# A gated message stage on one Trainium2 core: the gate's bias goes into PSUM by ScalarE copies, bank by bank, with the stage's queues reordered

## The diff under test

TensorE no longer writes the bias into `pg`. ScalarE copies b2, which now lies on all 128 partitions, into one PSUM bank after it has read the gates out of that bank (fill), and TensorE's second layer adds onto it; gates, fill and the waits between them go bank by bank, two tiles each. The order of the steps changes on two engines: ScalarE runs turn (gates and fill of both banks) of group s, hidden of s+2 and upper of s, and VectorE runs message of s, add of s-2, lower of s and the one-hots of s, where it ran lower and one-hots of s-1, add of s-2 and message of s. The preparation of b2 in three bf16 parts on VectorE goes away, the clearing of the sums moves from GpSimd to VectorE, and TensorE makes two matmuls of zeros at the start of the stage, one for each bank.

```diff
--- before.py
+++ after.py
@@ -1260,13 +1260,9 @@
         W1 = sb("W1", [2 * AT, D], F32)
         W2 = sb("W2", [128, 2, D], F32)
         b1 = sb("b1", [128, 2], F32)
-        b2f = sb("b2f", [3, D], F32)
-        b2r = sb("b2r", [3, D], F32)
-        b2h = sb("b2h", [3, D], BF16)
-        b2p = sb("b2p", [3, 2, D], BF16)
-        eye3 = sb("eye3", [3, 3], F32)
-        ones = sb("ones", [3, ET], BF16)
+        b2 = sb("b2", [ET, 1, D], F32)
         iota = sb("iota", [ET, ET], I16)
+        none = sb("none", [3, BANK], BF16)
         edge = tab["edge"]
         slots = sb("slots", [ET, NT], U32)
         slot = sb("slot", [ET, 2, EG], U32)
@@ -1284,21 +1280,21 @@
         ph = pb("ph", [128, 2, 2, EG // 2 * ET])
         pg = pb("pg", [ET, EG, D])
         pa = pb("pa", [P, 2, EG, D])
-        loaded, const, chain = map(sem, ("loaded", "const", "chain"))
+        loaded, const, cleared, begun, filled = map(sem, ("loaded", "const", "cleared", "begun", "filled"))
         attr_in = [sem("attr_in0"), sem("attr_in1")]
         gathered = [sem("gathered0"), sem("gathered1")]
         first_done, hid_done, second_done, gated, lanes, onehot, msg_done, summed, added, slotted = map(
             sem, ("first", "hid", "second", "gated", "lanes", "onehot", "msg", "summed", "added", "slots"))
         slots_seen, loads_seen, highd, lowd = map(sem, ("slots_seen", "loads_seen", "high", "low"))
         NLOAD = 6
-        NCONST = 6
+        NCONST = 3
         with nc.Block() as block:
             @block.sync
             def _(sp):
                 for i in range(2):
                     sp.dma_start(W1[i * AT:(i + 1) * AT, :], dram["L2_gnn_W1"]).then_inc(loaded, 16)
                 sp.dma_start(W2[:], dram["L2_gnn_W2"].rearrange("(h p) o -> p h o", p=128)).then_inc(loaded, 16)
-                sp.dma_start(b2f[:], dram["L2_gnn_b2"].partition_broadcast(3)).then_inc(loaded, 16)
+                sp.dma_start(b2[:, 0, :], dram["L2_gnn_b2"].partition_broadcast(ET)).then_inc(loaded, 16)
                 with nc.allow_non_contiguous_dma(reason="256 numbers, once"):
                     sp.dma_start(b1[:, 0:1], dram["L2_gnn_b1"][0:128].rearrange("(p a) -> p a", a=1)).then_inc(loaded, 16)
                     sp.dma_start(b1[:, 1:2], dram["L2_gnn_b1"][128:256].rearrange("(p a) -> p a", a=1)).then_inc(loaded, 16)
@@ -1315,14 +1311,9 @@
 
             @block.gpsimd
             def _(p):
-                p.memset(ones[:], 1.0).then_inc(const, 1)
-                p.memset(aggr[:], 0.0).then_inc(const, 1)
-                p.memset(eye3[:], 0.0).then_inc(const, 1)
-                p.wait_ge(const, 3)
-                p.affine_select(out=eye3[:], in_=eye3[:], compare_op=ALU.not_equal, fill=1.0, base=0,
-                                pattern=[[-1, 3]], channel_multiplier=1).then_inc(const, 1)
+                p.memset(none[:], 0.0).then_inc(const, 1)
+                p.tensor_copy(slots[:], edge[:, :, 0]).then_inc(const, 1)
                 p.iota(iota[:], pattern=[[1, ET]], base=0, channel_multiplier=0).then_inc(const, 1)
-                p.tensor_copy(slots[:], edge[:, :, 0]).then_inc(const, 1)
                 p.wait_ge(const, NCONST)
 
                 def gather(g, q, h):
@@ -1339,10 +1330,11 @@
 
             @block.tensor
             def _(pe):
+                pe.wait_ge(const, NCONST)
+                for j in range(0, EG, 2):
+                    nc.tensor.matmul(pg[:, j:j + 2, :].rearrange("p j f -> p (j f)"), none[:, 0:ET], none[:],
+                                     start=True, stop=True).then_inc(begun, 1)
                 pe.wait_ge(loaded, 16 * NLOAD)
-                pe.wait_ge(const, NCONST)
-
-                pe.wait_ge(chain, 11)
 
                 def first(g, q, h):
                     pe.wait_ge(attr_in[q], (h + 1) * (16 * EG))
@@ -1354,19 +1346,16 @@
                                                  start=True, stop=True)
                     m.then_inc(first_done, 1)
 
-                def bias(g, q, h):
-                    need(pe, gated, g)
-                    for j in range(0, EG, 2):
-                        nc.tensor.matmul(pg[:, j:j + 2, :].rearrange("p j f -> p (j f)"), ones[:],
-                                         b2p[:].rearrange("p a f -> p (a f)"), start=True, stop=True)
-
                 def second(g, q, h):
                     pe.wait_ge(hid_done, g + 1)
                     for j in range(EG):
+                        if j % 2 == 0:
+                            pe.wait_ge(filled, g * 2 + (1 + j // 2))
                         for i in range(2):
                             m = nc.tensor.matmul(pg[:, j, :], hid[:, q, j % 2, i, j // 2 * ET:(j // 2 + 1) * ET], W2[:, i, :],
                                                  start=False, stop=False, skip_group_check=True)
-                    m.then_inc(second_done, 1)
+                        if j % 2:
+                            m.then_inc(second_done, 1)
 
                 def add_up(g, q, h):
                     pe.wait_ge(lowd, g + 1)
@@ -1376,50 +1365,49 @@
                         nc.tensor.matmul(pa[:, q, j, :], oh[:, q, j, 0:P], high[:, q, j, :], start=True, stop=False)
                         m = nc.tensor.matmul(pa[:, q, j, :], oh[:, q, j, 0:P], low[:, q, j, :], start=False, stop=True)
                     m.then_inc(summed, 1)
-                skewed(pe, NEG, [(1, first), (-2, add_up), (0, bias), (0, second)])
+                skewed(pe, NEG, [(1, first), (-2, add_up), (0, second)])
 
             @block.scalar
             def _(a):
                 a.wait_ge(loaded, 16 * NLOAD)
+                a.wait_ge(begun, EG // 2)
 
                 def hidden(g, q, h):
                     a.wait_ge(first_done, g + 1)
-                    need(a, second_done, g - 1)
+                    need(a, second_done, (g - 1) * 2)
                     for i in range(2):
                         m = a.activation(hid[:, q, :, i, :], ph[:, :, i, :], ACT.Silu, bias=b1[:, i:i + 1])
                     m.then_inc(hid_done, 1)
 
-                def gates(g, q, h):
-                    a.wait_ge(second_done, g + 1)
+                def gates(g, b, q):
+                    a.wait_ge(second_done, g * 2 + (1 + b))
                     need(a, lowd, g - 1)
-                    a.activation(gate[:, q, :, :], pg[:], ACT.Tanh, scale=0.5).then_inc(gated, 1)
+                    a.activation(gate[:, q, 2 * b:2 * b + 2, :], pg[:, 2 * b:2 * b + 2, :], ACT.Tanh,
+                                 scale=0.5).then_inc(gated, 1)
+
+                def fill(g, b):
+                    need(a, gated, (g - 1) * 2 + (1 + b))
+                    a.copy(pg[:, 2 * b:2 * b + 2, :], b2[:].broadcast_to((ET, 2, D))).then_inc(filled, 1)
+
+                def turn(g, q, h):
+                    for b in range(2):
+                        gates(g, b, q)
+                        fill(g + 1, b)
 
                 def upper(g, q, h):
                     a.wait_ge(msg_done, g + 1)
                     need(a, summed, g - 1)
                     a.activation(high[:, q, :, :], msg[:, q, :, :], ACT.Copy, scale=64.0).then_inc(highd, 1)
-                skewed(a, NEG, [(-1, upper), (1, hidden), (0, gates)])
+                fill(0, 0)
+                fill(0, 1)
+                skewed(a, NEG, [(0, turn), (2, hidden), (0, upper)])
 
             @block.vector
             def _(v):
                 v.wait_ge(const, NCONST)
                 v.wait_ge(loaded, 16 * NLOAD)
 
-                n = [0]
-
-                def link(ins):
-                    n[0] += 1
-                    ins.then_inc(chain, 1)
-                    v.wait_ge(chain, n[0])
-                b2one = b2p[:, 0, :]
-                link(v.tensor_copy(b2h[:], b2f[:]))
-                link(v.tensor_scalar(b2one, b2h[:], eye3[:, 0:1], None, ALU.mult))
-                for part in (1, 2):
-                    link(v.tensor_tensor(b2f[:], b2f[:], b2h[:], ALU.subtract))
-                    link(v.tensor_copy(b2h[:], b2f[:]))
-                    link(v.tensor_scalar(b2r[:], b2h[:], eye3[:, part:part + 1], None, ALU.mult))
-                    link(v.tensor_tensor(b2one, b2one, b2r[:], ALU.add))
-                link(v.tensor_copy(b2p[:, 1, :], b2one))
+                v.memset(aggr[:], 0.0).then_inc(cleared, 1)
                 v.tensor_tensor(lane[:], edge[:, :, 1], tab["first"][:], ALU.subtract).then_inc(lanes, 1)
                 v.wait_ge(lanes, 1)
 
@@ -1430,7 +1418,7 @@
                     m.then_inc(onehot, 1)
 
                 def message(g, q, h):
-                    v.wait_ge(gated, g + 1)
+                    v.wait_ge(gated, g * 2 + 2)
                     v.wait_ge(gathered[q], (h + 1) * (16 * EG))
                     v.scalar_tensor_tensor(msg[:, q, :, :], gate[:, q, :, :], 1.0, hs[:, q, :, :], ALU.add,
                                            ALU.mult).then_inc(msg_done, 1)
@@ -1450,7 +1438,8 @@
                         need(v, added, g * EG + j)
```

(3 more changed lines are left out.)

## What the kernel has to compute

```python
def _L2_gnn_ref(h, edge_index, rbf, W1, b1, W2, b2, U1, c1, U2, c2):
    src, dst = (edge_index[0], edge_index[1])
    gate = jax.nn.sigmoid(jax.nn.silu(rbf @ W1 + b1) @ W2 + b2)
    msg = gate * h[src]
    aggr = jax.ops.segment_sum(msg, dst, num_segments=h.shape[0])
    upd = jax.nn.silu(jnp.concatenate([h, aggr], axis=-1) @ U1 + c1) @ U2 + c2
    return h + upd
...
x = _layernorm(x + _L2_gnn_ref(x, edge_index, edge_attr_64, ...), axis=-1)
```

## Where the time went without the edit

| | us |
|---|---|
| device time, median of 3 (lowest to highest) | 2459.8 (2459.53 to 2461.39) |
| profiled execution: its own time | 2463.99 |
| profiled execution: span in the trace | 2462.2 |
| message stage: its first instruction, to the last add into the sums | 1019.5 to 1716.6 |
| TensorE busy from 1400 to 1500, at a granted clock of 1.00 | 97.55 |
| VectorE, ScalarE, GpSimd busy in the same 100 us | 73.03, 48.40, 73.34 |

### One profiled run, no edit

The page is one execution under the profiler, slowest core; times in us unless marked ns, Lnnn a source line. Parts: engine busy times, 40 slices in busy tenths (PEclk is TensorE's granted clock), DMA queues, the critical chain, the costliest instruction groups (busy, mean ns, idle before and its releaser), DMA issues. The chain is left out here.

```text
span 2462.2 us, 36746 instructions
## 1 busy us (share of the span) xinstructions
PE 2051.5 (83%) x9303; PEld 1146.0 (47%) x9304; DVE 1577.9 (64%) x3858; ACT 1209.9 (49%) x1924; POOL 821.4 (33%) x851
## 2 busy tenths in 40 slices
PE   2777779989999999299999999996872787787787
PEld 1333335545555555177777677775551222222223
DVE  5999922321211123377777777776368999999996
ACT  1489802212212222255545454543455777787786
POOL 2777700002202112377777777775000000000000
PEclk9999779989999999599999999998985998898897
DMA  3500010000000010133333333334000000000000
GB/s 128 157 1 1 1 28 2 5 2 1 5 2 1 6 19 18 51 100 105 101 102 102 100 102 104 99 103 83 2 5 1 1 1 9 9 1 9 9 1 20
DMA packets 130493, 98.42 MB, mean 40 GB/s; under 512 B 77115, under 2 KB 115598, under 8 KB 130098
## 3 DMA queue, kind: packets, MB, share of 16 engines
q0 software_dynamic: 22848, 70.61, 10.3%
q1 hardware_dynamic: 103942, 22.74, 5.1%
q10 hardware_dynamic: 3564, 3.40, 0.4%
HBM read 89.41 MB, written 20.03 MB: 44 GB/s over the span
## 5 line engine op out<-in xcount | busy, mean ns | idle before, releaser
L975 PE MATMUL cv_py<-counts,part 125*128 125x500 fp8e4 (+1 forms) x2800 | 540.6, 356 | 12.8 <-DVE counts L1183 12.1
L1335 POOL DMA_INDIRECT gm_hs<-table,gm_slot x416 | 459.3, 1104 | 182.7 <-issue 100.8
L1880 PE MATMUL at_pn<-at_w,heads 125*65 125x500 f32 (+1 forms) x700 | 355.0, 620 | 95.8 <-DVE at_w L2121 95.5
L975 PEld LDWEIGHTS cv_py<-counts,part 125*128 125x128 f16 x2800 | 258.4, 98 | 290.2 <-DVE part L1220 12.5
L1367 PE MATMUL gm_pg<-gm_W,gm_hid 128*128 128x256 f32 x1664 | 389.2, 387 | 0.0
L1367 PEld LDWEIGHTS gm_pg<-gm_W,gm_hid 128*128 128x128 f32 x1664 | 309.6, 191 | 82.4 <-issue 44.6
L1400 ACT ACTIVATE gm_high<-gm_gate 128x1024 f16<-128x1024 f32 x104 | 109.9, 1057 | 275.8 <-DVE gm_gate L1435 275.8
L1082 POOL TENSOR_TENSOR cv_work<-cv_work,row_gamma 125x1024 f32<-125x1024 f32 (+1 forms) x21 | 44.4, 2114 | 598.8 <-ACT cv_work L1118 598.8
L770 PE MATMUL cs_acc<-cs_oh_k,cs_oh_s 128*125 128x500 bf16 x547 | 171.2, 434 | 72.6 <-DVE cs_oh_k L723 37.0
L2121 DVE SCALAR_TENSOR_TENSOR at_w<-at_e,counts 125x500 f32<-125x500 f32 (+1 forms) x350 | 211.9, 623 | 10.2 <-ACT at_e L1986 8.2
L2077 DVE SCALAR_TENSOR_TENSOR at_best<-at_masks,logit,at_best 125x500 f32<-125x500 f32 (+1 forms) x336 | 212.5, 679 | 0.8 <-ACT at_masks L1956 0.8
(11 more groups left out here) (315 smaller groups left out, 2957.6 us busy)
## 6 DMA issues: line engine op xcount, KB each, us to landing
gm_attr_t<-attr_t SPq DMA_DIRECT2D x416, 32.0 KB
attr_t<-in_edge_attr_t POOLq DMA_DIRECT2D x1, 12500.0 KB, 44.5
edge_all<-pairs SPq DMA_DIRECT2D x416, 1.0 KB, 1.6
gm_hs<-table,gm_slot POOLq DMA_INDIRECT x416
X<-in_x ACTq DMA_DIRECT2D x5, 625.0 KB
table<-X SPq DMA_DIRECT2D x6, 500.0 KB
out<-at_y POOLq DMA_DIRECT2D x6, 500.0 KB, 8.2
pairs<-nat SPq DMA_DIRECT2D x1, 768.0 KB
```

What stands on the lines that cost most here:

```text
L975: m = nc.tensor.matmul(py[:, g % 2, h, 0:k * P], part[:, i, h * 128:(h + 1) * 128], C[:, i, s0 * P:(s0 + k) * P], start=first and n == 0, ...
L1335: p.indirect_dma_start(out=hs[:, q, j, :], out_offset=None, in_=dram["table"], in_offset=bass.IndirectOffsetOnAxis(ap=slot[:, q, j:j + 1], ...
L1880: nc.tensor.matmul(pn[:, n % 2, 0:k * P], H[:, i, n % 2, :], w[:, u % WB, 0:k * P], start=first, stop=last).then_inc(used, 1)
```

## Forecast, written ahead of the run

GpSimd was to bound the message stage at 6.05 us a group, 0.4 us less than before, 40 us; with 5 us from the clearing leaving GpSimd's queue, together 45 us: 2415 us, within 2385 to 2508 us.

## Measured

The edit cost 3.2% of the run time.

| | before, us | changed, us |
|---|---|---|
| device time, median | 2460.6 (4 runs, 2459.53 to 2464.32) | 2539.06 (4 runs, 2538.51 to 2547.15) |
| ratio, 95% interval | 1 | 1.0324 (1.03 to 1.0347) |
| profiled execution: its own time; span | 2463.99; 2462.2 | 2547.15; 2545.4 |
| slot copy of the first group; last copy but one | 1026.44; 1690.66 | 1021.79; 1768.15 |
| mean distance from one group's slot copy to the next, last 97 groups | 6.42 | 7.27 |

The changed kernel is slower by 78 us. The loss lies in the message stage: between the same two slot copies it takes 746.4 us where it took 664.2 us, 82 us more, and it starts 4.65 us earlier. At the last slot copy but one the changed kernel is 77.5 us behind; the two profiled executions are 83.2 us apart, so the other 5.7 us come after it.

What follows compares the result with a forecast made beforehand.

Steps and rivals of the forecast that it cites:

- What bounds the stage: Message stage: a group of about 6.4 us repeats 104 times, with VectorE, TensorE and GpSimd nearly tied.
- the circle: VectorE's closed loop from message to message, 6.41 us with 1.2 us of waiting for ScalarE; about 5.2 us after the change.
- TensorE freed of the bias matmuls: Message stage: the bias matmuls leave TensorE, 0.60 us a group, which leaves it about 5.8 us.
- ScalarE has room for the fills: Message stage: ScalarE gets two copies of a bank, estimated 1.2 us, and stays under 5.2 us a group.
- GpSimd is the limit after the change, at 6.05 us a group: Message stage: GpSimd sets the pace after the change, 0.4 us a group less than before, which is 40 us.
- The sum without stalls: GpSimd's work in one group of the message stage: 0.2 + 0.8 + 4 x 0.95 + 3 x 0.3, 5.7 us.
- a guess of 0.35 us: GpSimd in the message stage: the extra per group wherever a gather issue meets message or lower, giving 6.05 us.
- The way to the other side: Message stage: lower meets GpSimd's fourth gather, two issues stretch; 6.9 to 7.0 us a group, 2505 us; slower 0.34.
- The start of the stage: Ahead of the first gather: the 5.63 us clearing leaves GpSimd's queue, 5 us gained.

## Review

### Why the prediction was wrong

**The outcome and its cause.** The kernel went from 2460.6 to 2539.06 us (ratio 1.0324, 1.03 to 1.0347); 2415 us had been forecast, within 2385 to 2508. The main cause is the new order of the steps on VectorE, not the fills: it moved the instruction that forms the low half of the messages (lower) behind the adds, where it lies over the fourth of the four gather issues of a group on GpSimd. A gather issue that begins under a VectorE instruction with two operands in SBUF (message or lower) ends only some 0.8 us after that instruction: 0.80 to 0.84 us in all 989 issues of the seven traces that took more than 1.0 us under one. One that begins ahead of the instruction, or up to 0.03 us into it, takes its 0.95 us. The fourth issue went from 0.95 to 1.61 us, and as messages wait for the gathered rows, the mean group went from 6.42 to 7.27 us. Over the last 97 groups that is 82 us, less 4.65 us by which the gathers start earlier: 77.5 us. The medians are 78.5 us apart, and the two profiled executions 83.2 us, of which 5.7 us come after the last slot copy but one of the stage. It was shown from both sides: with VectorE's order alone put back the kernel took 2462.79 us, and with that order alone changed in the kernel before, 2535.61 us. With lower's second operand taken from PSUM, in the same place and of the same length (and on 125 partitions in place of 128), the issue fell to 0.95 us and the kernel took 2462.48 us.

The Trainium skill (SBUF — State Buffer, "SBUF: two separate sides") says that VectorE and GpSimd share one pair of ports as an exclusive lock, that the instruction which starts first holds it to its end, also a VectorE instruction with two SBUF inputs where the GpSimd instruction reads SBUF, and that the other one blocks completely. By that rule one issue under message and one under lower are blocked (an issue reads its slots) and the one under the adds, with one operand in PSUM, is not; the trace agrees, with 1.86, 1.60 and 0.95 us. The other way round it shows no block: a lower that began 0.08 us into an issue, in the kernel before, took its 1.23 us.

**What bounds the stage: half right.** The prediction had three engines nearly tied before: VectorE in a circle of 6.41 us, with 1.2 us of waiting for ScalarE's fp16 copy in it, TensorE and GpSimd. Freeing the circle was worth nothing, because GpSimd was tied with it. In the kernel with the adds moved behind lower, VectorE no longer has that long wait, and message waits 0.74 us for its rows in a group of 6.41 us: about 1.85 us from the last issue's end until message starts, and 4.56 us from there to the end of the next group's last issue.

**TensorE freed of the bias matmuls: right, and worth nothing.** Its busy time fell by 55.9 us, and from 1400 to 1500 us it was busy for 77.6 us where it had been for 97.55. With the fills kept and VectorE's order put back it was busy for 88.61 us of the same 100, and a group took 6.47 us all the same. A full TensorE was not the limit.

**ScalarE has room for the fills: right.** Two fills a group are 1.18 us, as estimated (1.2). With the fills kept and VectorE's order put back, ScalarE was busy for 67.80 us of 100, or 4.4 us a group, and the kernel took as long as before. With each fill cut from 590 to 163 ns in the changed kernel, that took 2542.52 us, no less.

**GpSimd is the limit after the change, at 6.05 us a group: the step that failed.** The limit was named rightly, its size was not. The sum without stalls, 5.7 us, was raised by a guess of 0.35 us for the issues that meet message or lower. The one stretched issue of the kernel before already costs more, 0.79 us (1.74 less 0.95), which makes 6.5 us; that very group takes 6.48 us from slot copy to slot copy:

```profile
1303.21 0.19 POOL L1330 COPY gm_slot<-gm_slots 128x4 uint32 x1
...
1309.69 0.20 POOL L1330 COPY gm_slot<-gm_slots 128x4 uint32 x1
```

So GpSimd ran at its own limit before the change, and could go faster only where issues are stretched less. Instead a second one was stretched. Each of the two meetings costs its own amount, and they come in every group, because the engines lock onto each other: message starts a nearly fixed time after the last issue (2.04 us in the median, and 2.06 us after the slot copy that follows it at 1404.51 us), which lies over the second issue (2.25 us after the slot copy starts); and the adds take lower just to where the fourth begins. That is 0.91 us for the second (1.86 less 0.95) and 0.65 us for the fourth (1.60 less 0.95), so 5.7 + 0.91 + 0.65 = 7.26 us. The stalls are not chance meetings to be averaged, but a phase that repeats.

**The way to the other side: named, and sized too small.** The prediction had this very case, lower over the fourth issue, two stretched issues and a message that waits for its rows, as its strongest rival, at 6.9 to 7.0 us a group and 2505 us, with 0.34 for slower. From the start of message to the end of the last issue such a group has 5.2 us, so 6.9 to 7.0 us left 1.7 to 1.8 us from the last issue to the next message; it is 2.0 to 2.1 us, and that is the difference. The chances should have gone the other way: the place of lower could be read off the timeline of the kernel before. There the four adds have 2.11 us and message 1.23 us, together some 3.3 us (3.2 us in the changed kernel, from the start of message to lower), and the fourth issue begins 3.60 us after message (1305.15 us), so that a lower behind the adds would lie over it:

```profile
1302.91 2.11 DVE L1452 SCALAR_TENSOR_TENSOR aggr<-gm_pa,aggr 125x256 f32 x4
1305.15 1.23 DVE L1435 SCALAR_TENSOR_TENSOR gm_gate<-gm_gate,gm_hs 128x1024 f32<-128x1024 f32 x1
...
1308.75 0.94 POOL L1335 DMA_INDIRECT gm_hs<-table,gm_slot  x1 [0.30 <-issue]
```

The range ended at 2508 us, so hardly above the rival's own time, which stood on a delay that no row showed alone.

**The start of the stage: right.** GpSimd's queue starts on the gathers 4.65 us earlier and the first message comes 5.3 us earlier; 5 us had been forecast. The clearing of the sums, 5.63 us on GpSimd before, is now on VectorE.

### What to carry to other kernels

Where GpSimd issues gathers in a loop, list for each VectorE instruction beside it whether both its operands lie in SBUF, and lay the issues' start times over those, before any step on VectorE changes its place. A stretched issue counts as busy time (GpSimd was busy for 75.33 us in 100 us of the slow stage and for 73.34 us in the fast one), so look at the mean length of one issue, not at the share. An instruction may be freed of a wait and still cost time, when it lands where it holds up another engine's instruction.

### What the runs showed of the hardware that was not expected

- In all seven traces GpSimd pauses for 1.9 us more than usual before the second issue of a group, every 28 groups, so every 112 issues (in the changed kernel in the groups that begin at 1229.44, 1433.54 and 1637.47 us, in the kernel before at 1211.09, 1393.22 and 1574.20 us). In the kernel before, the first such pause also shifts the phase for good:

```profile
1212.27 0.96 POOL L1335 DMA_INDIRECT gm_hs<-table,gm_slot  x1 [0.79 <-POOL gm_slot L1330]
1215.45 0.94 POOL L1335 DMA_INDIRECT gm_hs<-table,gm_slot  x1 [2.21 <-issue]
```

  Its groups take about 6.25 us ahead of it, with message 2.97 us after the slot copy and the third issue stretched, and about 6.43 us behind it, with message 1.87 us after the copy and the second issue stretched. What the pause is was not tried.
- The clearing of the sums on VectorE, a memset that reads nothing, also went with a held gather issue: the issue took 7.76 us, had begun 0.88 us ahead of the clearing, and ended 0.82 us after the two-operand instruction behind it (1033.26 us, 0.53 us long). With lower's operand in PSUM it was a slot copy on GpSimd that met the clearing: begun 0.51 us ahead of it, it took 6.60 us in place of 0.2. The two-operand instruction may have its part in this; no run took them apart.
- From the last issue's end to message it is 1.86 us (median) in the kernel with the adds behind lower, 1.91 in the kernel before with the new order, and 2.04 in the changed one, with VectorE waiting for the rows. Where the difference of 0.1 to 0.2 us comes from stays open.
